# The place of the weighted sum in TensorE's order of the second attention

### What does this kernel compute?

```python
def _L0_attn_b_ref(x, wq, bq, wk, bk, wv, bv, wo, bo):
    ...
    q, k, v = (proj(wq, bq), proj(wk, bk), proj(wv, bv))
    scale = 1.0 / math.sqrt(H)
    scores = jnp.einsum('bhqd,bhkd->bhqk', q, k) * scale
    attn = jax.nn.softmax(scores, axis=-1)
    out = jnp.einsum('bhqk,bhkd->bhqd', attn, v)
    ...
```

### Which lines change?

The stage `weigh`, the weighted sum of the window before, moves in TensorE's list from behind the fourth score product to between the second and the third. In the order of the instructions it now stands behind the score products of heads 0 and 2 (interleaved with the maxima's products of the odd heads) and ahead of those of heads 1 and 3 (interleaved with those of the even heads). Its operands, its waits and the lists of the other engines are as they were.

```diff
                 windows([(0, 1, scores(0)), (LEAD_MAX, 1, maximum(1, 0)), (0, 1, scores(1)), (LEAD_MAX, 1, maximum(1, 1)),
+                         (-1, 1, weigh),
                          (0, 1, scores(2)), (LEAD_MAX, 1, maximum(0, 0)), (0, 1, scores(3)), (LEAD_MAX, 1, maximum(0, 1)),
-                         (-1, 1, weigh), (WIN - TURN_AT + 1, WIN, turn_max)])
+                         (WIN - TURN_AT + 1, WIN, turn_max)])
```

### What does the profiler show before the change?

How to read it: one execution, slowest core, us unless ns; L and a number is a source line. 1 busy time by engine, 2 the same in 40 slices (tenths; PEclk the granted TensorE clock), 3 DMA queues, 4 the chain that set the end, 5 groups by cost and what they waited for, 6 DMA issues and landing times. The chain is left out here.

```text
span 5539.1 us, 100547 instructions
## 1 busy us (share of the span) xinstructions
PE 4637.8 (84%) x30890; PEld 2387.2 (43%) x30890; DVE 3749.9 (68%) x7712; ACT 2962.4 (53%) x4812; POOL 1305.8 (24%) x1214
## 2 busy tenths in 40 slices
PE   7589888888888888889568967899999999956692
PEld 4334444444444444444455644333333333335461
DVE  5567666666676766666571267899999999858222
ACT  3357666666666666666111112588888888810110
POOL 2223223222223223222260056000000000037204
PEclk8779999999999999999779989799999999977796
DMA  6677666666666666665435557222222222132455
GB/s 178 193 221 206 190 191 200 190 193 193 199 197 198 194 198 200 197 191 155 140 109 165 166 182 254 60 61 57 61 61 55 60 58 62 39 101 79 131 178 158
DMA packets 643109, 819.69 MB, mean 148 GB/s; under 512 B 97592, under 2 KB 558384, under 8 KB 642521
## 3 DMA queue, kind: packets, MB, share of 16 engines
q1 hardware_dynamic: 621528, 770.94, 48.1%
q0 software_dynamic: 12288, 32.80, 1.9%
q10 hardware_dynamic: 8704, 8.93, 0.9%
HBM read 453.72 MB, written 359.40 MB: 147 GB/s over the span
## 5 line engine op out<-in xcount | busy, mean ns | idle before, releaser
L1123 DVE TENSOR_REDUCE Ba_nm<-Ba_pM 128x1 f32<-128x1024 f32 x1024 | 1205.3, 1219 | 138.0 <-PE Ba_pM L1083 138.0
L1144 ACT ACTIVATE Ba_probs<-Ba_pE 128x512 f32<-128x512 f32 x2048 | 1066.3, 604 | 240.7 <-PE Ba_pE L1067 232.8
L823 DVE TENSOR_REDUCE Aa_mpart<-Aa_pM 128x1 f32<-128x512 f32 x1024 | 707.6, 691 | 674.0 <-PE Aa_pM L717 653.7
L897 ACT ACTIVATE Aa_probs<-Aa_pE 128x1024 f32<-128x1024 f32 x1024 | 1048.9, 1024 | 133.3 <-PE Aa_pE L767 71.2
L717 PE MATMUL Aa_pM<-Aa_ks,Aa_qs 96*128 96x128 bf16 (+3 forms) x3456 | 826.8, 307 | 143.9 <-DVE Aa_mpart L823 124.5
L1083 PE MATMUL Ba_pM<-Ba_ks,Ba_qs 48*128 48x512 f32 x2048 | 814.3, 473 | 37.6 <-DMA Ba_ks<-kb_parts 34.2
L1067 PE MATMUL Ba_pE<-Ba_qs,Ba_ks 50*128 50x512 f32 x2048 | 749.7, 446 | 56.7 <-ACT Ba_probs L1144 23.2
L885 ACT COPY Aa_relsb<-Aa_pX 128x382 f32<-128x382 f32 x1024 | 489.4, 478 | 523.0 <-PE Aa_pX L685 505.5
L785 PE MATMUL Aa_pO<-Aa_probs,Aa_vals 128*32 128x256 f32 x8192 | 688.3, 409 | 72.7 <-ACT Aa_osb L903 39.2
L762 PE MATMUL Aa_pE<-Aa_qs,Aa_ks 99*128 99x512 bf16 (+3 forms) x2048 | 655.7, 321 | 37.9 <-issue 37.8
L1067 PEld LDWEIGHTS Ba_pE<-Ba_qs,Ba_ks 50*128 50x128 f32 x2048 | 339.8, 185 | 644.1 <-ACT Ba_probs L1144 557.1
(11 more groups left out here) (252 smaller groups left out, 5003.5 us busy)
## 6 DMA issues: line engine op xcount, KB each, us to landing
Aa_bias<-relative_rows SPq DMA_DIRECT2D x512, 384.0 KB, 4.2
relative_rows<-Aa_relsb SPq DMA_DIRECT2D x512, 382.0 KB, 3.9
Ba_qs<-qb_parts SPq DMA_DIRECT2D x384, 64.0 KB, 2.3
Ba_ks<-kb_parts SPq DMA_DIRECT2D x192, 128.0 KB, 4.4
vb<-Bp_vs SPq DMA_DIRECT2D x64, 256.0 KB, 3.2
qb_parts<-Bp_parts SPq DMA_DIRECT2D x32, 512.0 KB, 4.0
kb_parts<-Bp_parts SPq DMA_DIRECT2D x32, 512.0 KB, 3.5
Ba_vals<-vb SPq DMA_DIRECT2D x32, 512.0 KB, 3.8
```

Of the source, the lines that this page charges most:

```text
L823: nc.vector.reduce_max(part[:, 0:1], pM[:, 0, :], AX.X).then_inc(s["max_free"], 1)
L897: nc.scalar.activation(probs[:, kk % 4, :, :], pE[:, kk % 2, :, :], ACT.Exp).then_inc(s["probs"], 1)
L1123: nc.vector.reduce_max(nm[:, u % 2, at:at + 1], pM[:, odd, :, :].rearrange("p a k -> p (a k)"), AX.X, negate=True).then_inc(s["max_free"], 1)
L1144: nc.scalar.activation(probs[:, g % 2, HEADS[n], :], pE[:, ring_bank(w, n), :], ACT.Exp).then_inc(s["pe_free"], 1)
```

### How fast was the old version?

| | before |
|---|---|
| median of 3 runs (lowest to highest) | 5549.68 us (5544.68 to 5554.27) |
| the profiled execution's own time | 5540.85 us |
| its span | 5539.1 us |
| TensorE busy, over the span | 4637.8 us (84%) |
| VectorE busy, over the span | 3749.9 us (68%) |
| ScalarE busy, over the span | 2962.4 us (53%) |
| in 200 us of the second attention (3800 to 4000): TensorE, VectorE, ScalarE busy | 192.10, 180.96, 163.79 us |
| granted TensorE clock in that stretch | 1.00 |

### Did it help?

Slower: a run takes 2.0% more time than it did.

| | before | after |
|---|---|---|
| median of 4 runs each (lowest to highest) | 5551.98 us (5544.68 to 5558.01) | 5658.33 us (5647.91 to 5660.91) |
| ratio after / before, 95% interval | | 1.0200 (1.0176 to 1.0223); of the two medians 1.0192 |
| span of the profiled execution | 5539.1 us | 5658.4 us |
| first to last product of the weighted sums of the second attention | 3516.5 to 4870.9: 1354.4 us | 3525.8 to 4991.8: 1466.0 us |
| 3800 to 4000: TensorE, VectorE, ScalarE busy | 192.10, 180.96, 163.79 us | 180.80, 168.69, 151.40 us |

The kernel is 106 us slower by the medians. The two profiled executions differ by 119.3 us in span: the second attention, where the change lies, grew by 111.6 us, and 9.3 us stand ahead of its first weighted sum, at a point that lies between 3504.1 and 3525.8 us in the profiles of all eight kernels.

The account below looks back on a forecast made before the run. The prediction took a loop of waits among TensorE, VectorE and ScalarE, none of them full, to bound the second attention. It summed 5549.7 + 36 (windows) + 74 (copy and turn) = 5660 us, range 5600 to 5710 us.

Parts of the forecast that it names:

- The window: Second attention, each window: weighted sum waits for exps 2 and 3; 2.67 to 2.68 us, +0.07 in 512 windows, +36 us.
- The copy: Once per unit, 64 times: weighted sum waits for ScalarE's output copy behind exp 0, about 0.95 us more than exp 3 alone.
- The turn of the maxima: Once per unit: turned maxima take a ring bank, product 2 waits for exp 3, sum starts 0.43 later; 0.2 us added.
- breaks this loop: Second attention: the weighted sum fills the 0.39 us in which product 4 waited, so the old 2.61 us loop opens.
- The old loop: Second attention before: first product, exp 0, product 4 getting its bank, weighted sum, next first product; 2.61 us per window.
- the rival: Weighted sum never waits, VectorE's two maxima set the window, near 2.37 us; about 5430 us; chance of faster 0.07.
- the new loop: Second attention after: weighted sum 1.00, product 3 to exp 2 0.53, exps 2 and 3, signal 0.05; 2.67 to 2.68 us.
- The way to the other side: Exp 3 ends before products 1 and 2 are through; window near 2.37 us, about 5430 us; chance of faster 0.07.

### Why was the prediction right on the time, and where it failed?

The forecast was 5660 us, slower, from three terms; 5658.33 us was measured. A window is one round of four score products on TensorE, their four exponentials on ScalarE (exps 0 to 3) and one weighted sum on TensorE; the products go through a ring of three PSUM banks. Eight windows make a unit, and 64 units the second attention.

**The main cause: behind its old place the weighted sum had a whole window's products to hide ScalarE's work, and in its new place it has two.** The sum of a window needs that window's fourth exp, and products 3 and 4, whose exps come last, now stand directly behind the previous sum. So TensorE waits for ScalarE ahead of every sum, and once per unit for the copy of the output as well. An ordinary window grew from 2.61 to 2.67 us, and the one with the copy from at most 2.70 to at least 3.64; the latter alone is 63 us of the loss. The engines' work is unchanged; in 200 us of the stage TensorE's busy time fell from 192.1 to 180.8 us, at a granted clock of 1.00 both times.

**The window.** Forecast: a loop from one weighted sum through product 3 and exps 2 and 3 to the next, 2.67 us against 2.61, and 36 us in 512 windows. Measured: 2.67 against 2.61; six ordinary windows per unit, 64 units and about 0.06 us make some 23 us (over all 512 windows, as the forecast counts, 31). With the sum one product earlier still, so that a third exp stands in the loop, a window took 3.27 us and the kernel 5997 us.

**The copy.** Forecast: once per unit the sum waits for ScalarE's copy of the output, 0.95 us more than for exp 3 alone, 61 us in 64 units. Measured: the window with the copy took 2.65 to 2.70 us before and 3.64 to 3.68 after, 0.98 more, 63 us (0.92 and 59 us on top of the 0.06 of every window). In 57 units of the stage TensorE waited 57 times for the copy, 0.98 us each. With the copy moved a window earlier this window took 2.85 us and the kernel 5601.67 us; against the kernel before, measured beside each, the loss fell from 106 to 61 us. So the copy is over half of the stage's loss, and it lies in one window in eight.

**The turn of the maxima.** Forecast: once per unit the turned maxima take a bank of the ring, so that product 2 waits for exp 3 and the sum comes 0.43 us later; 0.2 us per unit more than before, 13 us. Measured: 3.09 against 2.81, 0.28 per unit, 18 us (0.22 and 14 us on top of the 0.06). The trace of the changed kernel has the waits as forecast: exps 2 and 3 end at 4013.63, the weight load of product 2 starts at 4013.68, and the sum at 4014.11.

```profile
4012.55 1.08 ACT L1145 ACTIVATE Ba_probs<-Ba_pE 128x512 f32<-128x512 f32 x2 [0.60 <-PE Ba_pE L1067]
...
4013.68 0.18 PEld L1067 LDWEIGHTS Ba_pE<-Ba_qs,Ba_ks 50*128 50x128 f32 x1 [0.30 <-ACT Ba_probs L1145]
...
4014.11 1.07 PE L1099 MATMUL Ba_pO<-Ba_probs,Ba_vals 128*32 128x512 f32 x8
```

These make 104 of the 111.6 us by which the stage grew. The rest is at its end, which the prediction didn't have: in the last unit TensorE has no more products of maxima between its waits, the granted clock fell to 0.50 (4965 to 4993 us; before, 0.59 from 4860 to 4872), and the last windows took 4.55 us; the changed kernel has six windows of over 3.8 us there, the kernel before one. With this end left out, and the first two terms some 5 and 2 us too large, that the forecast lies within 2 us of the measured median is luck; the three mechanisms are not.

**The step that failed: that the change "breaks this loop".** The old loop, of 2.61 us, runs from the first product behind the sum through its exp to the product that gets its bank, and on to the next sum. The prediction took it that the weighted sum in its new place fills the time in which product 4 waited for that bank, so that this loop opens, and it put the floor of the rival at 2.37 us, by VectorE's maxima. The old loop is still there. With the weighted sum taken from two windows before, so that it no longer waits for the exps just behind the last sum, and the copy out of its way, the window came back to 2.61 us and the kernel to 5568.70 us, 1.0043 (1.0027 to 1.0059) of the one before and not under it: the ring has three banks and four products stand between two sums, so the fourth waits for the first one's exp, whichever product is the first. In the changed kernel that is product 2, whose weight load stood idle for 0.46 us. The window came out right because the new loop, 2.67 us, is the longer of the two; the prediction did not set one against the other, so that much was luck. That both stand side by side is shown by halving one exp: exp 2, which is in both, gave 0.22 us per window (2.45 us), and exp 3, in the longer alone, 0.06 (2.61 us, where the ring's loop stops it).

**The way to the other side** (the sum never waits, and VectorE's maxima set the window) had a price of 5430 us, with a window of 2.37 us. No kernel tried here came near it; with all exps whole no ordinary window fell below 2.60 us. The end of the stage in the kernel before shows that it is not VectorE that holds the window there: from 4832 us on no maximum is left to take, the granted clock stays at 1.00 until 4860, and ordinary windows still take 2.60 to 2.61 us. In the first of these lines the busy times are those of TensorE, its weight loads, VectorE (0.00) and ScalarE, and 1.00 is the clock; the others are two weighted sums:

```profile
4840.00:4850.00 10.00, 8.19 (x49) 2.25 (x46) 0.00 (x0) 8.33 (x17) 0.00 (x0) 1.00 0.02 5
...
4843.74 1.07 PE L1099 MATMUL Ba_pO<-Ba_probs,Ba_vals 128*32 128x512 f32 x8
...
4846.35 1.06 PE L1099 MATMUL Ba_pO<-Ba_probs,Ba_vals 128*32 128x512 f32 x8
```

That three banks are what keeps the window at 2.61 us is read from these waits and from the halved exps; no kernel with a fourth bank was run.

The Trainium skill says in "PSUM — Partial Sum Buffer", section "Engine vs sequencer instructions", that matmuls start and complete in program order. The changed kernel's trace agrees: in the window with the copy the next product 3 did not pass the weighted sum that stood ahead of it and was held up for 0.95 us; the sum started at 4005.69, and the product at 4006.68. The Trainium skill, "Perfetto Trace Analysis", section "Optimization Strategy", says that "Consistent bubbles" which repeat on the engine that should be saturated can mean too little SBUF or PSUM for the next tile. The idle time of 0.39 to 0.46 us ahead of the fourth product of a window, in the old order, in the new one and in the new one with the sum of two windows before, looks to be of that kind: three banks for four products.

### What carries over to other kernels?

When an engine takes its instructions in order, another engine's work is hidden only behind what stands between the instruction that feeds it and the one that waits for it. So before a waiting instruction is moved, write down the loop through each wait in the new order, the old loop too: here the wait on the ring did not vanish when another instruction was put into its gap, it turned to another product. Look for the waits that come once per outer step (a copy of the output, a turn of maxima) beside the ones of each window: here one window in eight carried over half of the loss. When two loops are nearly as long, halving a part that only one of them holds tells them apart.

### What did the runs show of the hardware?

- ScalarE's exps of 128 x 512 overlap: each lasts 0.60 us, but four in a row take 2.07, a pitch of 0.49. Halving one spared 0.22 us (1.85). The Trainium skill, "ScalarE: Activation LUTs", section "What ACT_TABLE_LOAD costs", has 0.833 ns per element of a row, which for 256 elements is an estimate of 0.21 us; the trace agrees.
- The granted clock stayed at 1.00 through the windows of 2.67 us, but in the kernel with windows of 3.27 us, in which TensorE waited longer per window, it was 0.88 to 0.99 over most of the stage, a mean of the two levels 1.2 and 2.4 GHz (0.50 and 1.00), and part of the windows then took 4.4 to 4.8 us. In all eight kernels it fell to the lower level at the stage's end, behind the last products of the maxima; in the kernel before some 30 us behind them.
